# A gated graph layer on one core: one PSUM bank per tile sum, every fourth piece split in four blocks, the norm's statistics on ACT

## The diff under test

The sum of a whole tile goes to one PSUM bank, even tiles to one and odd tiles to the other; ACT copies it to `agg`, where DVE added two halves. In every fourth piece (s % 4 == 3) all four blocks are split. POOL subtracts 3, 2, 3, 2 blocks of four successive pieces as before, DVE 0, 1, 0, 2. The mean and the variance are taken on ACT by two passes with a running sum, one plain and one of squares, instead of on DVE. Some tiles of SBUF are shared (`msg_high` with `state_high`, `y` with `mixed`), the weights' preparation comes before the first transpose, and some small loads move from SP's queue to ACT's.

```diff
+        def split_blocks(s):
+            return PER if s % PER == PER - 1 else SPLIT
+
+        def pool_blocks(s):
+            return (SPLIT, SPLIT - 1, SPLIT, 2)[s % PER]
+
+        def vector_blocks(s):
+            return range(pool_blocks(s), split_blocks(s))
...
-        ps_a = bank("ps_a")
-        ps_b = bank("ps_b")
+        sums = (bank("ps_even"), bank("ps_odd"))
...
# VectorE: lows
-                if s >= LAG:
-                    if by_vector(s - LAG):
-                        subtract_low(t, s - LAG, first)
-                elif not first and by_vector(PIECES + s - LAG):
-                    subtract_low(t - 1, PIECES + s - LAG, False)
+                for back in range(LAG, LAG + 2):
+                    k = s - back
+                    if k < 0 and first:
+                        continue
+                    tile, piece = (t, k) if k >= 0 else (t - 1, PIECES + k)
+                    for b in vector_blocks(piece):
+                        if b - pool_blocks(piece) == back - LAG:
+                            subtract_low(tile, piece, b, first and k >= 0)
...
# VectorE: gru
-                if s == 3:
-                    ve.wait_ge(piece_used, PIECES * (u + 1))
-                    ve.wait_ge(a_copied, u + 1)
-                    nc.vector.tensor_tensor(agg, ps_b[:, :], sum_a[:, :], ALU.add).then_inc(agg_done, 1)
...
-                if s == 14:
-                    ve.wait_ge(sum_turned, u + 1)
-                    for h in range(QUADS):
-                        nc.vector.bn_stats(stats[:, h, :], ps_m[:, h * D:(h + 1) * D]).then_inc(stats_done, 1)
...
-                    for h in range(QUADS):
-                        nc.vector.bn_aggr(moments[:, h, :], stats[:, h, :]).then_inc(moments_done, 1)
...
             for q in range(QUARTERS):
                 split_x(q)
+            prepare_weights()
             for s in range(PIECES):
                 turn(0, s, True)
                 lows(0, s, True)
-                if s == 2:
-                    prepare_weights()
...
# ScalarE: rounding, copies, statistics
+                n = split_blocks(s)
+                nc.scalar.activation(highs[s % HALVES][:, 0:n * ROWS],
+                                     turned[:, s % RING, 0:n, :].rearrange("p b r -> p (b r)"),
                                      ACT.Copy).then_inc(high_done, 1)
...
+            def copy_highs(t, s, first):
+                for back in range(2):
+                    k = s - back
...
+                    for b in vector_blocks(piece):
+                        if b - pool_blocks(piece) == back:
+                            copy_high(tile, piece, b, first and k >= 0)
...
+                if s == 13:
+                    act.wait_ge(sum_turned, u + 1)
+                    for h in range(QUADS):
+                        nc.scalar.activation(y[:, h, :], ps_m[:, h * D:(h + 1) * D], ACT.Copy,
+                                             accum_out=totals[:, h:h + 1]).then_inc(totals_done, 1)
+                    act.wait_ge(totals_done, QUADS * (u + 1))
+                    nc.scalar.activation(minus_mean[:, :], totals[:, :], ACT.Copy, scale=-1.0 / D).then_inc(mean_done, 1)
+                if s == 14:
+                    act.wait_ge(mean_done, u + 1)
+                    for h in range(QUADS):
+                        nc.scalar.activation(y[:, h, :], ps_m[:, h * D:(h + 1) * D], ACT.Square,
+                                             bias=minus_mean[:, h:h + 1],
+                                             accum_out=squares[:, h:h + 1]).then_inc(squares_done, 1)
+                    act.wait_ge(squares_done, QUADS * (u + 1))
+                    nc.scalar.activation(var_eps[:, :], squares[:, :], ACT.Identity, bias=four_eps[:, 0:1],
+                                         scale=1.0 / D).then_inc(var_done, 1)
...
+            def copy_agg(u, odd):
+                act.wait_ge(piece_used, PIECES * (u + 1))
+                if not isinstance(u, int) or u:
+                    act.wait_ge(msg_mm, u)
+                nc.scalar.activation(agg, sums[odd][:, :], ACT.Copy).then_inc(agg_done, 1)
...
+            await_split()
+            load_chunk(0, 1)
             for s in range(PIECES):
                 next_chunk(0, s, False)
                 round_high(0, s, True)
-                copy_a(0, s)
+                copy_highs(0, s, True)
                 early(0, s)
-                if s == 0:
-                    await_split()
-                    load_chunk(0, 1)
...
# TensorE: products
+                if split_blocks(s) == SPLIT:
+                    pe.wait_ge(piece_turned, PIECES * t + s + 1)
+                    nc.tensor.matmul(ps[:, :], x_whole[:, s // PER, s % PER, :], turned[:, s % RING, SPLIT, :],
+                                     start=start, stop=False)
                 pe.wait_ge(high_done, PIECES * t + s + 1)
+                for b in range(split_blocks(s)):
+                    rhs = highs[s % HALVES][:, b * ROWS:(b + 1) * ROWS]
+                    nc.tensor.matmul(ps[:, :], x_block(x_low, x_low_last, s, b), rhs, start=False, stop=False)
+                    last = nc.tensor.matmul(ps[:, :], x_block(x_high, x_high_last, s, b), rhs, start=False, stop=False)
                 last.then_inc(high_used, 1)
```

More of the change, by code:

```diff
@@ L78, in low_by_vector @@
         return q % 2 == 1
-    def by_vector(s):
-        return s % 2 == 1
+    def split_blocks(s):
[4 more added lines that the diff above has]
+        return range(pool_blocks(s), split_blocks(s))
     def ve_lows(s):
-        return sum(by_vector(k) for k in range(s)) if s >= 0 else ve_lows(s + PIECES) - VE_TILE
+        return sum(len(vector_blocks(k)) for k in range(s)) if s >= 0 else ve_lows(s + PIECES) - VE_TILE
+    VE_TILE = sum(len(vector_blocks(k)) for k in range(PIECES))
     ctx = ExitStack()
@@ L99, in gated_graph_layer @@
         turned = sb("turned", [P, RING, PER, ROWS])
-        high = sb("high", [P, HALVES, SPLIT * ROWS], f32r)
-        low = sb("low", [P, HALVES, SPLIT * ROWS], f32r)
+        highs = [sb(f"high{k}", [P, split_blocks(PER - HALVES + k) * ROWS], f32r) for k in range(HALVES)]
+        lows_of = [sb(f"low{k}", [P, split_blocks(PER - HALVES + k) * ROWS], f32r) for k in range(HALVES)]
         x_high = sb("x_high", [P, TILES, SPLIT * D], f32r)
         x_low = sb("x_low", [P, TILES, SPLIT * D], f32r)
-        x_whole = sb("x_whole", [P, TILES, D])
-        work = sb("work", [P, 4, ROWS])
+        x_whole = sb("x_whole", [P, QUARTERS, SPLIT, D])
+        x_high_last = sb("x_high_last", [P, QUARTERS, D], f32r)
+        x_low_last = sb("x_low_last", [P, QUARTERS, D], f32r)
+        work = sb("work", [P, 3, ROWS])
         x_stage = raw[:, RAW // 2:, :, :].rearrange("p s g c -> p (s g c)").rearrange("p (b d) -> p b d", d=D)
         x_split = x_stage.rearrange("p (t b) d -> p t (b d)", b=PER)
-        agg, mixed, half_hn, y_flat = (work[:, k, :] for k in range(4))
+        agg, mixed, half_hn = (work[:, k, :] for k in range(3))
         tanh_z = half_hn
[L111 to L114, removed]
+        y = mixed.rearrange("p (h d) -> p h d", d=D)
         state_high = sb("state_high", [P, ROWS], f32r)
         state_low = sb("state_low", [P, ROWS], f32r)
+        msg_high, msg_low = state_high, state_low
         rows = sb("rows", [P, QUADS, D])
-        stats = sb("stats", [P, QUADS, 6])
-        moments = sb("moments", [P, QUADS, 2])
+        totals = sb("totals", [P, QUADS])
+        squares = sb("squares", [P, QUADS])
         rstd = sb("rstd", [P, QUADS])
         var_eps = sb("var_eps", [P, QUADS])
-        eps = sb("eps", [P, 1])
-        waited = sb("waited", [P, 1])
+        four_eps = sb("four_eps", [P, QUADS])
         minus_mean = sb("minus_mean", [P, QUADS])
@@ L196, in gated_graph_layer @@
         sum_turned = sem("sum_turned")
-        stats_done = sem("stats_done")
-        moments_done = sem("moments_done")
+        totals_done = sem("totals_done")
+        squares_done = sem("squares_done")
         var_done = sem("var_done")
@@ L293, in split_x @@
                                       x_split[:, x_tiles(q), 0:SPLIT * D]).then_inc(x_high_done, 1)
-                nc.vector.tensor_copy(x_whole[:, x_tiles(q), :],
-                                      x_split[:, x_tiles(q), SPLIT * D:]).then_inc(x_whole_done, 1)
+                last = (q + 1) * PER - 1
+                nc.vector.tensor_copy(x_high_last[:, q, :], x_split[:, last, SPLIT * D:]).then_inc(x_high_done, 1)
+                nc.vector.tensor_copy(x_whole[:, q, :, :],
+                                      x_split[:, last - SPLIT:last, SPLIT * D:]).then_inc(x_whole_done, 1)
                 if low_by_vector(q):
-                    ve.wait_ge(x_high_done, q + 1)
+                    ve.wait_ge(x_high_done, 2 * (q + 1))
+                    nc.vector.tensor_tensor(x_low_last[:, q, :], x_split[:, last, SPLIT * D:],
+                                            x_high_last[:, q, :].bitcast(fp32), ALU.subtract).then_inc(x_low_done_ve, 1)
```

(141 more changed lines are left out.)

44 lines of the change are left out of this document (16 added, 28 removed).

## The program it belongs to

```python
agg = adj @ x
msg = relu(agg @ W_msg.T + b_msg)
gi, gh = msg @ W_ih.T + b_ih, x @ W_hh.T + b_hh
i_r, i_z, i_n = split(gi, 3); h_r, h_z, h_n = split(gh, 3)
r, z = sigmoid(i_r + h_r), sigmoid(i_z + h_z)
n = tanh(i_n + r * h_n)
x1 = x + (1 - z) * n + z * x
out = (x1 - mean(x1)) / sqrt(var(x1) + 1e-5)      # over the last axis
```

## The kernel as it stood

| quantity | value |
|---|---|
| median of 3 runs | 918.71 us (918.05 to 920.65) |
| the profiled execution: its own time, its span | 917.77 us, 915.7 us |
| PE, PEld busy | 871.9 us (95%), 609.0 us (67%) |
| DVE busy | 780.9 us (85%) |
| ACT busy | 552.3 us (60%) |
| POOL busy | 778.7 us (85%) |
| HBM read | 277.29 MB |
| granted TensorE clock, mean | 0.991 |

### Profiler output for the unedited kernel

How to read it: one execution, slowest core, us unless ns; L and a number is a source line. 1 busy time by engine, 2 the same in 40 slices (tenths; PEclk the granted TensorE clock), 3 DMA queues, 4 the chain that set the end, 5 groups by cost and what they waited for, 6 DMA issues and landing times.

```text
span 915.7 us, 11883 instructions
## 1 busy us (share of the span) xinstructions
PE 871.9 (95%) x3292; PEld 609.0 (67%) x3292; DVE 780.9 (85%) x705; ACT 552.3 (60%) x581; POOL 778.7 (85%) x296
## 2 busy tenths in 40 slices
PE   3689999999999999999999999999999999999994
PEld 1357676767677676767767676676777667677772
DVE  2767898997989889798988979888897989899782
ACT  1255675656566665656656565765666576566672
POOL 3469888898988989898898989889898988989891
PEclk9999999999999999999999999999999999999997
DMA  9999999999999999989999998999999999999920
GB/s 253 294 325 325 317 326 322 316 319 343 284 354 330 308 320 317 343 286 359 318 314 320 314 343 291 361 320 308 323 307 343 300 348 324 308 337 335 344 75 23
DMA packets 151734, 281.59 MB, mean 308 GB/s; under 512 B 5031, under 2 KB 18734, under 8 KB 151726
## 3 DMA queue, kind: packets, MB, share of 16 engines
q1 hardware_dynamic: 78862, 145.18, 49.5%
q10 hardware_dynamic: 72864, 136.32, 45.0%
HBM read 277.29 MB, written 4.19 MB: 307 GB/s over the span
## 4 chain that ended last, share of the span: by engine, by line
PE 59%; DVE 14%; POOL 12%; issue 6%; DMA 5%; SPq 2%; ACT 1%; DVEq 1%; POOLq 0%; ACTq 0%
POOL low L577 12%; PE ps_a L631 11%; PE ps_a L637 9%; PE ps_a L636 9%; DVE turned L319 9%; PE ps_a L647 8%; DMA raw<-in_adj 5%; PE ps_b L647 5%; PE ps_b L631 3%; PE ps_b L636 2%; PE ps_b L637 2%; DVE low L326 2%; PE ps_m L687 2%; DVE stats L377 1%; SPq L213 1%
## 5 line engine op out<-in xcount | busy, mean ns | idle before, releaser
L577 POOL TENSOR_TENSOR low<-turned,high 128x1536 fp32r<-128x1536 f32 (+1 forms) x256 | 752.5, 2957 | 101.0 <-ACT high L469 48.8
L319 DVE STREAM_TRANSPOSE turned<-raw 128x2048 f32<-128x2048 f32 x256 | 579.6, 2288 | 96.1 <-DMA raw<-in_adj 94.2
L469 ACT ACTIVATE high<-turned 128x1536 fp32r<-128x1536 f32 x256 | 379.7, 1489 | 312.0 <-DVE turned L319 110.5
L636 PE MATMUL ps_a<-high,x_low 128*128 128x512 f32 x384 | 201.2, 524 | 0.9 <-ACT high L469 0.9
L636 PE MATMUL ps_b<-high,x_low 128*128 128x512 f32 x384 | 198.5, 517 | 0.1
L637 PE MATMUL ps_a<-high,x_high 128*128 128x512 f32 x384 | 151.5, 394 | 0.0
L637 PE MATMUL ps_b<-high,x_high 128*128 128x512 f32 x384 | 151.1, 394 | 0.0
L631 PE MATMUL ps_a<-turned,x_whole 128*128 128x512 f32 x256 | 132.6, 600 | 6.3 <-DVE turned L319 6.3
L631 PE MATMUL ps_b<-turned,x_whole 128*128 128x512 f32 x256 | 130.6, 591 | 0.0
L647 PE MATMUL ps_b<-low,x_high 128*128 128x512 f32 x384 | 110.6, 396 | 4.6 <-DVE low L326 4.6
L647 PE MATMUL ps_a<-low,x_high 128*128 128x512 f32 x384 | 109.7, 394 | 4.5 <-DVE low L326 4.5
(11 more groups left out here) (95 smaller groups left out, 519.9 us busy)
## 6 DMA issues: line engine op xcount, KB each, us to landing
raw<-in_adj SPq DMA_DIRECT2D x126, 1024.0 KB, 12.6
raw<-in_adj ACTq DMA_DIRECT2D x126, 1024.0 KB, 13.5
rows<-in_x SPq DMA_DIRECT2D x16, 256.0 KB, 11.1
out<-work SPq DMA_DIRECT2D x15, 256.0 KB, 9.6
raw<-in_x ACTq DMA_DIRECT2D x8, 256.0 KB, 10.0
raw<-in_x SPq DMA_DIRECT2D x8, 256.0 KB, 9.0
raw<-in_adj ACTq DMA_DIRECT2D x4, 512.0 KB, 13.3
raw<-in_adj SPq DMA_DIRECT2D x4, 512.0 KB, 14.9
```

The source lines that it names most:

```text
L319: nc.vector.transpose(dst, src).then_inc(piece_turned, 1)
L469: nc.scalar.activation(high[:, s % HALVES, :], turned[:, s % RING, 0:SPLIT, :].rearrange("p b r -> p (b r)"), ACT.Copy).then_inc(high_done, 1)
L577: nc.gpsimd.tensor_tensor(low[:, s % HALVES, 0:n], turned[:, s % RING, :, :].rearrange("p b r -> p (b r)")[:, 0:n], high[:, s % HALVES, 0: ...
L636: nc.tensor.matmul(ps[:, :], x_low[:, s, b * D:(b + 1) * D], rhs, start=False, stop=False)
```

## Measured

New time over old: 1.0568, so slower.

The changed kernel takes 970.79 us (969.63 to 973.48) against 918.54 us for the kernel before in the same comparison: 1.0568 times as long, 95% interval 1.0541 to 1.0596. It is 52 us slower. Its profiled execution has a span of 968.8 us. The prediction was 910 us, range 901 to 920.

What follows compares the result with a forecast made beforehand. The prediction took TensorE to bound the kernel. From 918.7 us it took 11 us for TensorE and 2 for the start, added 1.5 for the end and 2.5 for transfers and ACT's tightness: about 910 us, range 901 to 920.

Steps and rivals of the forecast that it cites:

- TensorE bounds the kernel, and 11 us of its work go away: In 64 of 256 pieces, three split products replace the unsplit one, removing 11 us of TensorE time, all on the path.
- ACT's added work costs nothing, since ACT has slack: ACT's extra copies, roundings and statistics were charged nothing for busy time, as ACT was at 64% of the stretch.
- ACT becomes tight in pieces 13 to 15: Late in a tile, ACT has little slack; 2.5 us charged for this and for meeting the transfers more often.
- The start gives 2 us, the end takes 1.5 us: Earlier weights' preparation and an earlier ACT request save about 2 us; exposed last-tile statistics on ACT add 1.5 us.
- The strongest way to slower: In fourth pieces TensorE waits for DVE's second subtracted block: half of 42 us, about 931 us; chance of slower overall 0.15.

## Review

### Why the prediction was wrong

**The main cause.** The change puts the norm's statistics on ACT, ahead of ACT's request for half of a chunk. ACT then asked 2.7 us after SP, in the mean, for one chunk of four, and that chunk took 20.7 instead of 14.7 us from the first request to the last landing. Putting the statistics back on DVE gave 923.5 instead of 970.8 us. Only making SP wait, so that both halves were asked for together, gave 944.2 us. The converse holds as well: in the kernel before, moving ACT's request behind one rounding, with no work added, gave 979.6 us, and holding SP's request back too brought that down to 930.9 us. Of those 49 us some 35 came with a low clock: half of the tiles held 3.4 to 6.8 us at 1.2 GHz, each next to a pause of 3.9 to 5.2 us of TensorE, and took 60.5 us instead of 55.4. In the changed kernel that share was small, about 6 us.

**Why apart is dear.** SP's bands are SBUF partitions 0 to 63 and ACT's are 64 to 127. While one queue works alone, only half of the partitions are written, at 206 GB/s, against 378 GB/s with both. With both queues dealt the same half, in step, the whole kernel ran at 213 GB/s and took 1349 us; with the bands dealt in the same way but the two queues on opposite halves it took 944 to 962 us. The queue that asked later also began late: in 13 of 14 tiles its first packet came 5.9 to 6.6 us after its request, whether it had asked 1.4 or 2.9 us after the other, and 1 to 4 us after it when both asked together. The Trainium skill, page "SBUF — State Buffer", section "Door 1: The DMA port swizzle", says that partitions 0 to 63 reach 8 of the 16 ports, with a limit of about 218 GB/s. The 206 and 213 GB/s measured here agree with it.

**Step by step.**

- *TensorE bounds the kernel, and 11 us of its work go away.* TensorE did have less to do, but it was not the only bound. The transfers stood at a share of 0.97, and DVE had waited for them for 94 us. The saving does not show even with the statistics on DVE: that kernel took 923.5 us, where 905 to 918 were expected, and TensorE idled for 15.4 us between 100 and 850 us instead of 4.8. The profile puts 10.6 us of that down to ACT's roundings, which the prediction had charged at nothing; no run took them alone.
- *ACT's added work costs nothing, since ACT has slack.* This is the step that failed. ACT had slack by its busy share (64%, now 71% between 500 and 800 us), but it also asks for transfers, and a request waits behind the arithmetic that stands ahead of it. The prediction saw that ACT becomes tight in pieces 13 to 15 and charged 2.5 us for that and the transfers together. By the runs, the statistics on ACT cost 47 us, of which 26.5 are the requests asked for apart. Of the other 21 us the traces show where they were lost and not why. With both requests together, TensorE waited 21.9 us for DVE's subtractions and 14.0 us for ACT's roundings, against 3.7 and 10.6 us with the statistics on DVE. Whether the late loads or ACT's added work made these late stays open; in the kernel before, where only lateness was at play, 1.7 us of it cost 12 us.
- *The start gives 2 us, the end takes 1.5 us.* Right in kind: the first message product came 4.1 us earlier, and the stretch behind the last one was 0.9 us longer.
- *The strongest way to slower: TensorE waits for DVE's second block, 931 us.* By itself the second block does not do this: the kernel that keeps it and has the statistics on DVE took 923.5 us, and TensorE waited 3.7 us for subtractions. With the statistics on ACT these waits did grow, to 17.6 us in the changed kernel, so the way that was named is part of the loss. The larger part came by a way that was not named, the requests asked for apart.

### What to carry to other kernels

An engine that also asks for transfers is not free because its busy share is low: look at what stands ahead of each request in its order, and compare the times of the requests of two queues that share a load. Where two queues write the two halves of the SBUF partitions, keep them in step; if one must be late, it can be cheaper to hold the other back, as it was twice here. To let each request span all partitions would be another way, not tried here. A full transfer share at a lower GB/s is the sign to look for. And where a late load leaves TensorE idle, look at its granted clock behind the pause before the whole loss is put down to the transfer.

### What the runs showed of the hardware

- A queue that wrote 64 of 128 partitions moved 206 GB/s while the engines' share read 1.06; two queues on opposite halves moved 378 GB/s; two on the same half 213 GB/s.
- The Trainium skill, page "SBUF — State Buffer", section "Can I just issue two DMAs to hit both halves?", says that two transfers at once, one at partition 0 and one at partition 64, gained only 6% over one. These runs differ: 378 against 206 GB/s. The measurement decides for this case.
- The queue that asked later, SP or ACT, sent its first packet 5.9 to 6.6 us after its request, in the records of packets of the four kernels that ask 1.4 to 2.9 us apart. In the kernels that ask together it was 1 to 4 us. Why the later queue waits so long was not found.
- In the kernel with ACT's request behind a rounding, the granted clock was 0.50 from 513.2 to 520.0 us, after TensorE had been idle since 510.3 us. With no such stretch a tile took 55.4 us, with one 60.5 us.
- ACT asked for a transfer 0.23 us after the start of a rounding of 1.48 us that stood ahead of the request in its order, so the end of that rounding is not the moment of the request.
